# Two-layer graph kernel: hidden state h turned over by way of DRAM for most batches, aggregation three steps ahead, side work placed anew

**Profile.** How to read it: one execution, slowest core, us unless ns; L and a number is a source line. 1 busy time by engine, 2 the same in 40 slices (tenths; PEclk the granted TensorE clock), 3 DMA queues, 4 the chain that set the end, 5 groups by cost and what they waited for, 6 DMA issues and landing times.

```text
span 715.5 us, 12497 instructions
## 1 busy us (share of the span) xinstructions
PE 699.8 (98%) x4230; PEld 621.5 (87%) x4230; DVE 454.1 (63%) x1132; ACT 475.4 (66%) x864; POOL 461.9 (65%) x429
## 2 busy tenths in 40 slices
PE   5998999999999999999999999999999999999997
PEld 5886988989988898888988888898888989888897
DVE  6997666756766666665766756676666754735432
ACT  5678767676766667676676676767776676745443
POOL 5968676676666766576676666766677575653443
PEclk9999999999999999999999999999999999999999
DMA  9996655066542466344662555425755145300101
GB/s 227 251 214 149 175 126 142 31 148 148 148 118 58 120 148 179 87 102 116 155 159 60 118 146 146 127 56 124 188 131 140 38 116 121 85 5 1 30 24 36
DMA packets 99711, 83.93 MB, mean 117 GB/s; under 512 B 8768, under 2 KB 91968, under 8 KB 99648
## 3 DMA queue, kind: packets, MB, share of 16 engines
q1 hardware_dynamic: 98464, 82.35, 47.1%
q10 hardware_dynamic: 1184, 0.79, 0.4%
HBM read 74.71 MB, written 8.39 MB: 116 GB/s over the span
## 4 chain that ended last, share of the span: by engine, by line
PE 89%; ACT 1%; DVE 1%; issue 1%; POOL 0%; DVEq 0%; ACTq 0%
PE att L937 8%; PE att L935 8%; PE att L936 8%; PE agg L935 8%; PE agg L937 8%; PE agg L936 8%; PE bank_s L935 7%; PE bank_s L937 7%; PE bank_s L936 7%; PE bank_t L935 6%; PE bank_t L937 6%; PE bank_t L936 6%; PE bank_t L1113 2%; ACT h L535 0%; DVE xs L739 0%
## 5 line engine op out<-in xcount | busy, mean ns | idle before, releaser
L467 POOL TENSOR_TENSOR lo<-pf,hi 128x512 fp32r<-128x512 f32 x128 | 166.1, 1297 | 186.8 <-ACT hi L640 186.6
L401 POOL TENSOR_TENSOR lo<-a_t,hi 128x512 fp32r<-128x512 f32 x124 | 160.5, 1296 | 6.0 <-ACT hi L508 4.9
L907 DVE TENSOR_TENSOR pf<-bank_s,a_t 128x512 f32<-128x512 f32 x118 | 81.3, 689 | 103.9 <-ACT bank_s L627 103.3
L937 PE MATMUL att<-v_hi,lo 128*128 128x258 f32 x512 | 144.4, 282 | 0.0
L935 PE MATMUL att<-v_hi,hi 128*128 128x258 f32 x512 | 144.2, 282 | 0.0
L936 PE MATMUL att<-v_lo,hi 128*128 128x256 f32 x512 | 144.1, 281 | 0.0
L627 ACT ACTIVATE bank_s<-bank_s,gk 128x512 f32<-128x512 f32 x118 | 77.9, 660 | 87.8 <-PE bank_s L937 86.6
L640 ACT ACTIVATE hi<-pf 128x512 fp32r<-128x512 f32 x128 | 80.8, 631 | 65.2 <-DVE pf L907 61.5
L936 PEld LDWEIGHTS att<-v_lo,hi 128*128 128x128 f32 x512 | 96.5, 189 | 4.3
L935 PEld LDWEIGHTS att<-v_hi,hi 128*128 128x128 f32 x512 | 96.3, 188 | 4.3
L937 PEld LDWEIGHTS att<-v_hi,lo 128*128 128x128 f32 x512 | 96.7, 189 | 0.0
(11 more groups left out here) (181 smaller groups left out, 1456.5 us busy)
## 6 DMA issues: line engine op xcount, KB each, us to landing
rows<-in_adj_dram SPq DMA_DIRECT2D x124, 256.0 KB, 4.7
nat<-in_adj_dram SPq DMA_DIRECT2D x240, 128.0 KB, 2.7
xs<-in_x_dram SPq DMA_DIRECT2D x60, 128.0 KB, 4.0
out_dram<-xs SPq DMA_DIRECT2D x60, 128.0 KB, 2.4
rows<-in_adj_dram SPq DMA_DIRECT2D x6, 128.0 KB, 3.7
xs<-in_x_dram SPq DMA_DIRECT2D x4, 64.0 KB, 2.7
xs<-in_x_dram ACTq DMA_DIRECT2D x4, 64.0 KB, 2.9
rows<-in_adj_dram ACTq DMA_DIRECT2D x2, 128.0 KB, 3.5
```

What stands on the lines that cost most here:

```text
L401: pool.tensor_tensor(lo[:, adj_buf(n)], a_t[:, n % RING], hi[:, adj_buf(n)], ALU.subtract).then_inc(a_lo_ready, 1)
L467: pool.tensor_tensor(lo[:, w], pf[:, t % 2], hi[:, w], ALU.subtract).then_inc(p_lo_ready, 1)
L907: dve.tensor_tensor(pf[:, t % 2], score_bank(b, t), a_t[:, (TILES * b + t) % RING], ALU.mult).then_inc(p_ready, 1)
L937: return pe.matmul(dst, l_lo, r_hi, start=False, stop=stop)
```

**Starting point.**

| what | value |
|---|---|
| median of three runs | 717.38 us |
| time of the profiled execution | 717.26 us |
| span of the profile | 715.5 us |
| TensorE busy | 699.8 us (98%) |
| VectorE busy | 454.1 us (63%) |
| ScalarE busy | 475.4 us (66%) |
| GpSimd busy | 461.9 us (65%) |
| TensorE busy from 185 to 270 us (about one batch) | 84.95 of 85 us |
| granted clock | 1.00 in every stretch |
| longest waits of TensorE after 20 us | 1.5 us (scores, on VectorE), 0.7 and 0.6 us (transposes of h, on ScalarE), 0.6 us (aggregation, on GpSimd) |

**Task.**

```python
h = relu(layernorm(x))
x = x + adj @ (h @ W + b) / adj.sum(-1, keepdims=True)
h = relu(layernorm(x))
q, k, v = h @ Wq.T + bq, h @ Wk.T + bk, h @ Wv.T + bv
w = adj * exp(q @ k.T)
x = x + (w / w.sum(-1, keepdims=True)) @ v
```

**Change tried.** LEAD, the number of steps by which aggregation runs ahead, goes from 2 to 3; the preparation of adj stays four steps ahead (AHEAD). The split of g, the layer norm of h and the sums and splits that go with them move one step earlier, and the tables of side work are set anew. For batches 1 to 7, the second half of batch 7 apart, TensorE no longer transposes h: VectorE transposes it within 32x32 blocks, SyncE writes it to a DRAM tensor in order of channels and reads it back, and ScalarE and VectorE make the high and low parts from what was read. In the first batch one value product, a row sum and a split move from ahead of the loop into it. `TILES` is 16, `KT` 8, `QT` 4, `B` 8; a place of a table is (step, position), a value is (kind, batches later, index).

```diff
-AHEAD, LEAD = 4, 2
+AHEAD, LEAD = 4, 3
-SIDE = {(6, 1): ("y", 1, 0), (6, 3): ("y", 1, 1), (8, 1): ("h", 1, 0), (8, 3): ("h", 1, 1),
-        (9, 3): ("v", 1, 0), (10, 3): ("v", 1, 1), (11, 2): ("z", 1, 0), (12, 1): ("z", 1, 1),
-        (12, 3): ("v", 1, 2), (13, 2): ("v", 1, 3), (14, 1): ("y", 1, 2), (14, 3): ("y", 1, 3),
-        (0, 1): ("h", 0, 2), (0, 3): ("h", 0, 3), (1, 3): ("z", 0, 2), (2, 2): ("z", 0, 3),
-        (3, 1): ("v", 0, 4), (4, 1): ("v", 0, 5), (4, 3): ("v", 0, 6), (5, 2): ("v", 0, 7)}
-FIRST = {(0, 1): None, (0, 3): None, (1, 1): ("h", 0, 2), (1, 3): ("h", 0, 3), (2, 2): ("z", 0, 2),
-         (3, 1): ("z", 0, 3), (3, 3): ("v", 0, 4), (4, 1): None, (4, 2): ("v", 0, 5), (4, 3): None,
-         (5, 1): ("v", 0, 6), (5, 2): None, (5, 3): ("v", 0, 7), (6, 1): None, (6, 2): ("y", 1, 0)}
-LAST = {(1, 3): None, (2, 1): ("z", 0, 2), (2, 2): None, (3, 1): ("z", 0, 3), (3, 3): ("v", 0, 4)}
-SUMS = {1: [(1, 1)], 3: [(1, 2)], 4: [(1, 3)], 6: [(1, 4), (1, 5)], 8: [(1, 6)], 9: [(1, 7)], 14: [(2, 0)]}
-H0 = {11: (2, 2), 12: (2, 3), 14: (2, 4), 0: (1, 5), 2: (1, 6), 3: (1, 7)}
+SIDE = {(5, 2): ("y", 1, 0), (5, 3): ("y", 1, 1), (9, 2): ("h", 1, 0), (9, 3): ("h", 1, 1),
+        (10, 2): ("v", 1, 0), (11, 1): ("v", 1, 1), (11, 3): ("z", 1, 0), (12, 2): ("z", 1, 1),
+        (13, 1): ("y", 1, 2), (13, 3): ("y", 1, 3), (14, 2): ("v", 1, 2), (15, 1): ("v", 1, 3),
+        (0, 3): ("h", 0, 2), (1, 1): ("h", 0, 3), (1, 3): ("z", 0, 2), (2, 2): ("z", 0, 3),
+        (3, 1): ("v", 0, 4), (3, 3): ("v", 0, 5), (4, 1): ("v", 0, 6), (4, 3): ("v", 0, 7)}
+FIRST = {(0, 2): ("v", 0, 3), (0, 3): None, (1, 1): ("h", 0, 2), (1, 3): ("h", 0, 3), (2, 2): ("z", 0, 2),
+         (3, 1): ("z", 0, 3), (3, 3): ("v", 0, 4), (4, 1): ("v", 0, 5), (4, 3): ("v", 0, 6),
+         (5, 1): ("v", 0, 7)}
+LAST = {(0, 1): ("h", 0, 2), (0, 3): ("h", 0, 3), (1, 1): None, (1, 3): None, (2, 1): ("z", 0, 2),
+        (2, 2): None, (3, 1): ("z", 0, 3), (3, 3): ("v", 0, 4), (4, 1): ("v", 0, 5), (4, 3): ("v", 0, 6),
+        (5, 2): ("v", 0, 7)}
+SUMS = {0: [(1, 1)], 2: [(1, 2)], 3: [(1, 3)], 5: [(1, 4), (1, 5)], 7: [(1, 6)], 8: [(1, 7)], 10: [(2, 0)]}
+H0 = {11: (2, 2), 12: (2, 3), 13: (2, 4), 15: (2, 5), 0: (1, 6), 2: (1, 7)}
 H0_AHEAD = {10: (2, 0), 11: (2, 1)}
 XB = {11: (2, 0), 13: (2, 1), 1: (1, 2), 5: (1, 3)}
 X1B = {8: (1, 0), 9: (1, 1), 0: (0, 2), 2: (0, 3)}
-SUMS_FIRST = {1: [], 2: [(1, 1)]}
-H0_FIRST = {0: None, 1: (1, 5)}
+SUMS_FIRST = {0: [], 1: [(1, 0)], 2: [(1, 1)], 3: [(1, 2), (1, 3)]}
+H0_FIRST = {0: None, 1: (1, 5), 2: (1, 6), 3: (1, 7)}
 XB_FIRST = {0: (1, 1), 1: None, 2: (1, 2)}
...
+        def moved(a, c):
+            return NC * (a - 1) + c
         def weight_buf(b, t):
             return t % 4 if b == B - 1 else t % 2
+        def by_tile(cols):
+            return cols.rearrange("p (k g r) -> p k g r", k=QT, g=G)
+        def by_group(cols):
+            return cols.rearrange("p (g k r) -> p k g r", g=G, k=QT)
...
                     sp.wait_ge(w_ready, 1)
                 for g in (0, 2, 1, 3):
                     sp.dma_start(xs[R * g:R * g + R, s:s + QT], x_v[a, c, g]).then_inc(x_got[c], 16)
+            def send_h(a, c):
+                sp.wait_ge(hb_ready, 2 * moved(a, c) + 2)
+                for k in range(CH):
+                    sp.wait_ge(htf_in[k], 16 * moved(a, c))
+                for g in range(G):
+                    sp.dma_start(ht_dram.rearrange("(e l) (g x) -> g l e x", l=R, g=G)[g],
+                                 hb[R * g:R * g + R].rearrange("l e k x -> l e (k x)")).then_inc(hb_out, 16)
+            def fetch_h(a, c):
+                sp.wait_ge(hb_out, LOAD * (moved(a, c) + 1))
+                if moved(a, c) > 0:
+                    sp.wait_ge(ht_lo_ready, nth(4, a, 2 * c - 1))
+                for k in range(CH):
+                    sp.dma_start(htf[:, k], ht_dram[P * k:P * k + P]).then_inc(htf_in[k], 16)
...
@@ -338,10 +378,13 @@
             load_nat(1, 0)
             load_nat(1, 1)
             load_rows(6)
-            load_nat(1, 2)
             for b in range(B):
                 for t in range(TILES):
+                    if t in (7, 15) and b + 1 < B and not by_pe(b + 1, t // KT):
+                        send_h(b + 1, t // KT)
+                        fetch_h(b + 1, t // KT)
                     if t % 4 == 3 and 4 * b + t // 4 + 7 < 4 * B:
                         load_rows(4 * b + t // 4 + 7)
                     if t == 0 and b + 2 < B:
...
                     pool.tensor_tensor(lo[:, w], pf[:, t % 2], hi[:, w],
@@ -473,8 +516,8 @@
                     n = TILES * (b + 1) + t + AHEAD
                     if n < TILES * B:
                         adj_lo(n)
-                    if t in (6, 14) and b + 1 < B:
-                        rstd_x1(b + 1, 0 if t == 6 else 2)
+                    if t in (5, 13) and b + 1 < B:
+                        rstd_x1(b + 1, 0 if t == 5 else 2)
                     xb = planned(XB, XB_FIRST, b, t)
                     if xb and b + xb[0] < B:
...
-                    act.wait_ge(ht_done, nth(4, a, n - 1))
+                    act.wait_ge(ht_lo_ready, nth(4, a, n - 1))
                 for k in range(2):
                     act.activation(h1[:, 2 * (n % 2) + k], xs[:, x_tile(a, 2 * n + k)], ACT.Relu,
                                    bias=nmr1[:, n % 2, k:k + 1],
@@ -542,9 +585,13 @@
                 kind, a, n = side
                 bank = side_bank(*side)
                 cols = slice(Q * (n // 2), Q * (n // 2) + Q)
-                if kind == "h":
-                    act.wait_ge(ht_done, nth(4, a, n))
+                if kind == "h" and by_pe(a, n // 2):
+                    act.wait_ge(ht_done, n + 1 if a == 0 else n + 3)
                     act.activation(ht_hi[:, n % 2, cols], bank, ACT.Copy).then_inc(ht_hi_ready, 1)
+                elif kind == "h":
+                    act.wait_ge(htf_in[n % 2], 16 * (moved(a, n // 2) + 1))
+                    act.activation(by_tile(ht_hi[:, n % 2, cols]), by_group(htf[:, n % 2]),
+                                   ACT.Copy).then_inc(ht_hi_ready, 1)
                 elif kind == "z":
                     act.wait_ge(z_done, nth(4, a, n))
...
@@ -628,10 +673,10 @@
                                    bias=gk[:, t % KT:t % KT + 1]).then_inc(exp_ready, 1)
                     if b == 0 and t == 0:
                         h1_relu(0, 2)
-                    if t in (7, 15) and b + 1 < B:
-                        h1_relu(b + 1, 0 if t == 7 else 2)
+                    if t in (6, 14) and b + 1 < B:
+                        h1_relu(b + 1, 0 if t == 6 else 2)
                     side_hi(side_at(b, t, 1))
-                    if t in (5, 13) and b + 1 < B:
+                    if t in (4, 12) and b + 1 < B:
                         g_split(b + 1, t // KT)
...
@@ -726,6 +771,14 @@
                 if a > 0 or c > 0:
                     dve.wait_ge(rsum_ready, nth(KT, a, QT * c + QT - 1 - QT))
                 dve.reciprocal(rinv0[:, :], rsum[:, QT * c:QT * c + QT]).then_inc(rinv0_ready, 1)
+            def transpose_h(a, n):
+                k = slice(2 * (n % 2), 2 * (n % 2) + 2)
+                dve.wait_ge(h1_ready, nth(KT, a, 2 * n + 1))
+                dve.wait_ge(hb_out, LOAD * moved(a, n // 2))
+                dve.transpose(hb.rearrange("p e k x -> p k e x")[:, k],
+                              h1[:, k].rearrange("p k (e x) -> p k e x", x=R)).then_inc(hb_ready, 1)
             def layer0_end(a, n):
...
@@ -760,6 +813,10 @@
                 cols = slice(Q * (n // 2), Q * (n // 2) + Q)
                 if kind == "y":
                     layer0_end(a, n)
+                elif kind == "h" and not by_pe(a, n // 2):
+                    dve.wait_ge(ht_hi_ready, nth(4, a, n))
+                    dve.tensor_tensor(by_tile(ht_lo[:, n % 2, cols]), by_group(htf[:, n % 2]),
+                                      by_tile(ht_hi[:, n % 2, cols]), ALU.subtract).then_inc(ht_lo_ready, 1)
                 elif kind == "h":
                     dve.wait_ge(ht_hi_ready, nth(4, a, n))
...
@@ -901,6 +957,8 @@
                     side_lo(side_at(b, t - 1, 3))
                     if t == 1 and b > 0:
                         output(b - 1, 1)
+                    if t in (7, 15) and b + 1 < B and not by_pe(b + 1, t // KT):
+                        transpose_h(b + 1, 2 * (t // KT) + 1)
                     dve.wait_ge(exp_ready, nth(TILES, b, t))
                     dve.wait_ge(a_t_ready, nth(TILES, b, t))
...
@@ -915,9 +973,10 @@
                         dve.wait_ge(p_ready, nth(TILES, b, t))
                         transpose_tile(n)
                     if b == 0 and t == 0:
+                        h0_split(1, 3)
                         h0_split(1, 4)
                     side_lo(side_at(b, t, 1))
-                    if t in (5, 13) and b + 1 < B:
+                    if t in (4, 12) and b + 1 < B:
                         g_rest(b + 1, t // KT)
                         invert_sums(b + 1, t // KT)
```

(54 more changed lines are left out.)

**After the run.** Change in run time: +9.1%.

The changed kernel takes 783.14 us (779.77 to 785.79, four runs) against 717.25 us: a ratio of 1.0912, with a 95% interval of 1.0892 to 1.0932. It is slower by 66 us, where 25 were forecast. The profiled execution took 779.77 us, with a span of 778.0 us and a mean granted clock of 0.998; the other three had 0.989 to 0.996.

What follows compares the result with a forecast made beforehand. The prediction took TensorE as the bound, busy 84.95 of 85 us in a middle batch. From 717.4 us it took off 15.2 (transposes) and 2 (first-step waits), added 46 of new waits: 746, taken as 742, range 712 to 754.

Steps and rivals of the forecast that it cites:

- The main cause: Aggregation three steps ahead, adj still four: its low part is wanted one step later, not two, so TensorE waits.
- The waits that it counted: TensorE before aggregation: about 0.7 us after steps 1 and 9, 1.0 after 7, 2.8 after 4, about 2 after 10.
- the sum of the waits, 46 us: TensorE waiting for late low parts of adj: 16 us in seven batches, 29 in six, 1 in one more.
- 2 us less of waits: First step: its waits of 1.5, 0.6 and 0.6 us on the chain of waits may shrink by 2 us.
- its sum of 746: Whole kernel: 717.4 - 15.2 - 2 + 46 = 746 us, taken as 742.
- The gain: TensorE's transposes of h, gone in 13 of 16 half batches: 26 groups at 0.58 us give back 15.2 us.
- The rival: Follow-up experiments' rival theory: h's round trip through DRAM, with more work on VectorE, starves TensorE; no chance given.
- the forecast's way to the other side: Low parts come in time, TensorE stays full, about 701 us; chance of a faster kernel 0.21.

**Why the prediction had the side right and the size wrong.**

The forecast was 742 us, with a range of 712 to 754 us; the kernel takes 783.14 us.

**The main cause was named.** Aggregation was moved to three steps ahead while adj is still prepared four ahead, so the low part of adj that GpSimd makes last in a step is read by TensorE one step later, not two. The forecast saw that this chain (exp, product with adj, high part, low part of the weights, low part of adj) takes 6.2 us and more, while a step without side work lasts 4.2 us. The runs show it both ways: the kernel before with aggregation three steps ahead, and little else changed, took 770.94 us, 53.8 us more than before, and the changed kernel with adj prepared five steps ahead took 740.68 us, 42.5 us less than with four. TensorE's wait for that low part is 0.6 us before, 43.9 us after, and 4.6 us with five ahead. The forecast rested on each engine doing its list in order. The Trainium skill, PSUM — Partial Sum Buffer, section "Engine vs sequencer instructions", calls the queues of ScalarE, VectorE and GpSimd strict FIFO. The trace agrees: in step 4 the low part of adj stood behind inverse deviations that waited 0.51 us for VectorE, and with those two pieces swapped in steps 4 and 10 the changed kernel took 752.46 us, 30.7 less.

**The waits that it counted were close.** It gave 2.8 us to the aggregation of step 5 (measured 2.9), 1.0 to that of step 7 (0.96), 0.7 to step 9 (0.84), 0.7 to step 1 (0.62) and 2.0 to step 11 (2.7). The 6.2 us of the chain were read in a step with two groups of transposes, not a plain one; the groups come behind the scores there, and the two steps before it give 6.5 and 6.6 us.

**The step that failed is the sum of the waits, 46 us.** It stood for all that TensorE would lose. The profile counts 43.9 us of waits for the low part of adj, so that part was near; but by the gaps between matmul starts (how much later a start comes than the usual spacing allows), TensorE's loss grew from 7.4 us to 78.5 us, that is by 71. The forecast put the rest at nothing. Matmuls start more slowly after each wait, which the gaps hold and the waits do not (2.9 us of gap for 2.7 of wait in step 5). In step 1 the product of values waits 1.31 us for the output of the batch before, which VectorE finishes behind the low part of h, and ScalarE had a row sum and two normalizations to do before the high part of h; z waits 0.76 us for the low part of h. With adj five steps ahead, the row sum moved back and the output first, the gap before the values fell from 2.22 us (with five ahead alone) to 0.38 and the time from 740.68 to 731.55 us. Steps 10 and 2, where none was forecast, have gaps of 0.50 and 0.36 us before the aggregation. The first batch, where 2 us less of waits than before were hoped for, lost 11.3 us; 2.6 of them are a wait of the transposes of h for the value product that the change had moved into the loop. Beyond that, the forecast went from its sum of 746 down to 742 on the ground that a late step absorbs part of the next; the gaps of a batch add up without that.

**The gain was over-sized.** The forecast took 0.58 us for a group of four transposes from a step in which TensorE also waited for h, and so 15.2 us for 26 groups. A group without a wait adds 0.44 us in the kernel before, 11.4 us for 26. With adj five ahead, the kernel with transposes on TensorE took 751.48 us and the one with h by way of DRAM 740.68, a net difference of 10.8 us.

**The rival did not bear out.** The forecast gave the way by DRAM time to spare, and h was never late from it: in the changed kernel no engine's wait is ended by the read of h. With h transposed on TensorE at the new places and all else as changed, the waits for the low part stayed at 40.3 us (the kernel took 804.37 us, as the transposes also waited for their banks). That the low parts come in time, with a time of about 701 us, was the forecast's way to the other side; 42 waits for them in one execution say no.

**A smaller part is the clock.** TensorE of the kernel before ran at a granted clock of 1.00; the four runs of the changed one had 0.989 to 0.998 and lasted 779.8 to 785.8 us, those with the lower clock the longest.

**What to carry to other kernels.**

When a consumer is moved ahead, count the distance in steps between the making of each of its inputs and its reading, and compare the chain from the step's start to that input with the shortest step, not the mean one; a producer that stays where it was loses the same step. On an engine that works in order, put what the bottleneck reads next ahead of what is wanted later: two lines moved were worth 30.7 us here. A piece taken off the bottleneck is worth its spacing in a stretch without waits (0.44 us a group here, not 0.58).

**What the runs showed of the hardware.**

The low part of h is a subtraction on VectorE. Its rows, before and after (times, then shortest, median and longest in ns, first and last start):

```profile
L765 DVE TENSOR_TENSOR ht_lo<-bank_t,ht_hi x31: 651/676/692, 39.8 to 662.1; 128x512 fp32r<-128x512 f32 x31
...
L818 DVE TENSOR_TENSOR ht_lo<-h,ht_hi x26: 649/692/1782, 118.1 to 690.3; 128x512 fp32r<-128x512 f32 x26
```

From a PSUM bank it took 668 ns in the mean and 692 at most; from SBUF, with both inputs there, 972 in the mean, under the same shape. Seven of the 26 took 1.78 us, all of them beside work of GpSimd, which was slowed too; the other nineteen took 0.65 to 0.69. Timeline of GpSimd, VectorE and TensorE, kernel after:

```profile
113.90 1.29 POOL L444 TENSOR_TENSOR lo<-a_t,hi 128x512 fp32r<-128x512 f32 x1
...
118.09 1.81 POOL L444 TENSOR_TENSOR lo<-a_t,hi 128x512 fp32r<-128x512 f32 x1
119.86 1.75 POOL L458 TENSOR_TENSOR xs<-xs,bv_all 128x512 f32<-128x512 f32 x1
...
118.06 2.39 DVE L818 TENSOR_TENSOR ht_lo<-h,ht_hi 128x512 fp32r<-128x512 f32 x2 [1.22 <-ACT ht_hi L593]
...
119.95 0.50 PE L996 MATMUL agg<-hi,h_hi 128*128 128x512 f32 x1 [0.23 <-POOL lo L444]
```

GpSimd's low part took 1.81 us, not 1.29, and the aggregation of step 10 started 0.05 us after its end: the 0.5 us lost there and the gap of 0.5 us in step 10 are of one size, though no run tests that the one makes the other. The Trainium skill, SBUF — State Buffer, section "Who interferes with whom", says that a VectorE instruction with two SBUF inputs contends with a GpSimd instruction that reads SBUF. The trace agrees, with 0.69 us stretched to 1.78 in those seven; in six others VectorE kept its 0.65 us and the subtraction of GpSimd beside it took 1.72 us, not 1.29.

After a stretch in which TensorE was busy for only 2.38 of 5 us, its granted clock in the next one was 0.66, a mean of the two levels of 1.2 and 2.4 GHz. Windows of the kernel after, and matmuls from the second one:

```profile
60.00:65.00 5.00, 2.38 (x12) 1.77 (x13) 4.97 (x8) 3.61 (x8) 4.65 (x6) 1.00 0.69 166
65.00:70.00 5.00, 5.00 (x21) 4.13 (x20) 1.21 (x3) 3.66 (x7) 4.72 (x4) 0.66 0.80 164
...
65.99 0.63 PE L997 MATMUL agg<-lo,h_hi 128*128 128x512 f32 x1
66.41 0.63 PE L998 MATMUL agg<-hi,h_lo 128*128 128x512 f32 x1
```

At the lower level a matmul of 512 columns began 0.42 us after the one before, not 0.23, so what stood ahead of it cost more than its own idle time. The wait of 2.68 us in step 5 of a middle batch had no such aftermath: that batch's granted clock is 1.00. In the kernel with aggregation three steps ahead and little else changed, the same gap of 2.8 us stands in step 5 of every middle batch; one of these has a granted clock of 1.00 and takes 93.3 us, the four others have 0.98 and take 94.8 to 94.9.
